# Five expert widths, rows turned ahead of each unit, other output banks, and a loop of two on TensorE

### What does this kernel compute?

```python
cap = max(1, int(CAP_FACTOR * N * K / E))        # 640 rows for each of 32 experts
w, idx = _gate(xf, wg)
fe = idx.reshape(-1)
oh = jax.nn.one_hot(fe, E, dtype=jnp.int32)
pos = (jnp.cumsum(oh, axis=0) * oh).sum(-1) - 1
keep = pos < cap                                  # rows past the 640th are dropped
...
xe = xp[buf_tok].reshape(E, cap, DIM)
h = jax.nn.silu(jnp.einsum('ecd,edh->ech', xe, w1)) * jnp.einsum('ecd,edh->ech', xe, w3)
out = jnp.einsum('ech,ehd->ecd', h, w2) * buf_w.reshape(E, cap, 1)
y = jnp.zeros((N + 1, DIM), x.dtype).at[buf_tok].add(out.reshape(E * cap, DIM))[:N]
z = jax.nn.silu(xf @ sw1) * (xf @ sw3) @ sw2
return (y + z).reshape(shape)
```

### Which lines change?

`WIDTHS` becomes 384, 448, 512, 576, 640. A last tile of output rows may then have 64 rows. A chunk of the next expert's rows is turned ahead of each chunk of hidden units, not behind it, and ScalarE and VectorE split it before they work on that chunk. The output tiles go in order 0 to 4, to banks 6, 7, 4, 5, 3 whatever the width. On TensorE the two halves of a wide expert's chunk are no longer written out but are a loop of two, whose output bank and rows come from the loop's register. The first expert's rows have a buffer of their own. VectorE splits the second of the next expert's weights two output tiles in, not one.

```diff
 ST = CAP // P
-WIDTHS = [CAP - i * P for i in range(2, -1, -1)]
+WIDTHS = [CAP - i * P // 2 for i in range(4, -1, -1)]
 NW = len(WIDTHS) - 1
...
-
-LEAVE = [4, 3, 0, 1, 2]
...
                             raw=[at(f"w_raw{m}", 8 * m, [P, C, D]) for m in range(3)],
-                            xe=at("xe", 24, [P, ST, D]))
+                            xe=[at(f"xe{u}", 24 + 10 * u, [P, ST, D]) for u in range(2)])
         e = {"xT": tuple(at(f"xeT_{part}", kb, [P, 2, C, CAP], F32R) for part, kb in (("hi", 52), ("lo", 72))),
...
             pool.indirect_dma_start(
-                out=self.xe[:, t, :], out_offset=None, in_=self.xn_dram,
+                out=self.xe[min(e, 1)][:, t, :], out_offset=None, in_=self.xn_dram,
                 in_offset=bass.IndirectOffsetOnAxis(ap=self.slots[:, e % E, t, 0:1], axis=0)
...
         block = ctx.enter_context(nc.Block())
-        TURN = 6
+        TURN, O_BANKS = 6, (6, 7, 4, 5, 3)
...
-        def o_banks(width):
-            return [4, 5, 0, 1, 2] if width > 512 else [2, 3, 4, 5]
-
...
             tiles = -(-width // P)
-            order = [t for t in LEAVE if t < tiles]
-            return [(n, t, min(P, width - t * P), 1 if n else ST + 1 - tiles) for n, t in enumerate(order)]
+            return [(t, min(P, width - t * P), 1 if t < tiles - 1 else ST - t) for t in range(tiles)]
...
         def _(pool):
-            pool.wait_ge(s["turned"], C)
             ahead.gather(pool, 1)
...
                     ahead.gather(pool, e + 2)
-                for n, t in enumerate(LEAVE):
-                    pool.wait_ge(s["o_ready"], ST * (e + 1) + n + 1)
+                for t in range(ST):
+                    pool.wait_ge(s["o_ready"], ST * (e + 1) + t + 1)
                     pool.indirect_dma_start(
...
         def _(pe):
-            def turn(c, bank):
+            def turn(xe, c, bank):
                 for t in range(ST):
...
             for c in range(C):
-                turn(c, 2 * c)
+                turn(xe[0], c, 2 * c)
...
             def expert(e, width):
-                units = units_of(width)
-                by, per_turn = 2 * C // len(units), len(units) // C
                 now = bass.ds(e & 1, 1)
-                for n, (hc, cut) in enumerate(units):
-                    if n == 0:
-                        pe.wait_ge(s["xT_split"], e * C + C)
-                        pe.wait_ge(s["o_ready"], e * ST + ST - 1)
-                    elif n == 1:
-                        pe.wait_ge(s["o_ready"], e * ST + ST)
-                    elif n >= 3:
-                        pe.wait_ge(s["gated"], e * (2 * C) + by * (n - 2))
+                halves = len(units_of(width)) // C
+                part = width // halves
+
+                def products(hc, bank, cut):
+
                     for m in range(2):
-                        if n == 0:
+                        if hc == 0 and halves == 1:
                             pe.wait_ge(raw_split[m], e + 1)
                         for d in range(C):
-                            mm = matmul(pe, ps[:, 2 * (n % 3) + m, 0:cut.stop - cut.start],
-                                        tuple(w[:, d, hc * P:(hc + 1) * P] for w in W[m]),
+                            mm = matmul(pe, ps[:, bank(m), 0:part], tuple(w[:, d, hc * P:(hc + 1) * P] for w in W[m]),
                                         tuple(x[:, now, d, cut].rearrange("p a n -> p (a n)") for x in xT),
                                         d == 0, d == C - 1)
-                    mm.then_inc(s["h_made"], by)
-                    if n % per_turn == per_turn - 1:
-                        c = n // per_turn
-                        if c == 0:
-                            pe.wait_ge(gathered, e * (16 * ST) + 32 * ST)
-                        pe.wait_ge(s["xT_split"], e * C + C + c)
-                        turn(c, TURN)
-                banks, tiles = o_banks(width), tiles_of(width)
-
-                def o_part(n, t, rows, hc):
-                    return matmul(pe, ps[0:rows, banks[n], :], tuple(g[:, hc, t * P:t * P + rows] for g in gs),
+                    mm.then_inc(s["h_made"], 2 // halves)
+
+                for hc in range(C):
+                    if hc == 0:
+                        pe.wait_ge(gathered, e * (16 * ST) + 32 * ST)
+                        pe.wait_ge(s["o_ready"], e * ST + 2)
+                    pe.wait_ge(s["xT_split"], e * C + C + hc)
+                    turn(xe[1], hc, TURN)
+                    if halves == 1:
+                        if hc == 1:
+                            pe.wait_ge(s["o_ready"], e * ST + ST)
+                        elif hc == 3:
+                            pe.wait_ge(s["gated"], e * (2 * C) + 2)
+                        products(hc, lambda m: 2 * (hc % 3) + m, slice(0, part))
+                        continue
+                    first, second = 2 * (2 * hc % 3), 2 * ((2 * hc + 1) % 3)
+                    with pe.Fori(0, 2) as h:
+                        if hc == 0:
+                            for m in range(2):
+                                pe.wait_ge(raw_split[m], e + 1)
+                            pe.wait_ge(s["o_ready"], e * ST + ST - 1 + h)
+                        else:
+                            pe.wait_ge(s["gated"], e * (2 * C) + 2 * hc - 1)
+                        pair = h * second + (1 - h) * first
+                        products(hc, lambda m: bass.ds(pair + m, 1), bass.ds(h * part, part))
+                tiles = tiles_of(width)
+
+                def o_part(t, rows, hc):
+                    return matmul(pe, ps[0:rows, O_BANKS[t], :], tuple(g[:, hc, t * P:t * P + rows] for g in gs),
                                   tuple(w[:, hc, :] for w in W[2]), hc == 0, hc == C - 1)
...
                 pe.wait_ge(raw_split[2], e + 1)
+                pe.wait_ge(s["xT_split"], e * C + 2 * C)
                 pe.wait_ge(s["g_split"], e * (2 * C) + 2 * C - 2)
-                for n, t, rows, stands_for in tiles[:2]:
+                for t, rows, stands_for in tiles[:2]:
                     for hc in range(C - 1):
-                        o_part(n, t, rows, hc)
+                        o_part(t, rows, hc)
                 pe.wait_ge(s["g_split"], e * (2 * C) + 2 * C)
-                for n, t, rows, stands_for in tiles[:2]:
-                    o_part(n, t, rows, C - 1).then_inc(s["o_made"], stands_for)
-                for n, t, rows, stands_for in tiles[2:]:
+                for t, rows, stands_for in tiles[:2]:
+                    o_part(t, rows, C - 1).then_inc(s["o_made"], stands_for)
+                for t, rows, stands_for in tiles[2:]:
                     for hc in range(C):
-                        mm = o_part(n, t, rows, hc)
+                        mm = o_part(t, rows, hc)
                     mm.then_inc(s["o_made"], stands_for)
...
                     w = cut.stop - cut.start
+                    if n % per_turn == 0:
+                        c = n // per_turn
+                        act.wait_ge(s["turned"], e * C + C + c + 1)
+                        act.copy(xT[0][:, following, c, :].rearrange("p a n -> p (a n)"),
+                                 ps[:, TURN:TURN + 2, :].rearrange("p k n -> p (k n)")[:, 0:CAP]
+                                 ).then_inc(s["xT_hi"], 1)
                     act.wait_ge(s["h_made"], e * (2 * C) + by * (n + 1))
...
                         ahead.split_hi(act, e, 2)
-                    if n % per_turn == per_turn - 1:
-                        c = n // per_turn
-                        act.wait_ge(s["turned"], e * C + C + c + 1)
-                        act.copy(xT[0][:, following, c, :].rearrange("p a n -> p (a n)"),
-                                 ps[:, TURN:TURN + 2, :].rearrange("p k n -> p (k n)")[:, 0:CAP]
-                                 ).then_inc(s["xT_hi"], 1)
                 for m in range(2):
...
                     w = cut.stop - cut.start
+                    if n % per_turn == 0:
+                        c = n // per_turn
+                        dve.wait_ge(s["xT_hi"], e * C + C + c + 1)
+                        dve.tensor_tensor(xT[1][:, following, c, :].rearrange("p a n -> p (a n)"),
+                                          ps[:, TURN:TURN + 2, :].rearrange("p k n -> p (k n)")[:, 0:CAP],
+                                          xT[0][:, following, c, :].bitcast(F32).rearrange("p a n -> p (a n)"),
+                                          ALU.subtract).then_inc(s["xT_split"], 1)
                     dve.wait_ge(s["silu_made"], e * (2 * C) + by * (n + 1))
...
                         ahead.split_lo(dve, e, 2)
-                    if n % per_turn == per_turn - 1:
-                        c = n // per_turn
-                        dve.wait_ge(s["xT_hi"], e * C + C + c + 1)
-                        dve.tensor_tensor(xT[1][:, following, c, :].rearrange("p a n -> p (a n)"),
-                                          ps[:, TURN:TURN + 2, :].rearrange("p k n -> p (k n)")[:, 0:CAP],
```

(12 more changed lines are left out.)

### What does the profiler show before the change?

How to read it: one execution, slowest core, us unless ns; L and a number is a source line. 1 busy time by engine, 2 the same in 40 slices (tenths; PEclk the granted TensorE clock), 3 DMA queues, 4 the chain that set the end, 5 groups by cost and what they waited for, 6 DMA issues and landing times. The chain is left out here.

```text
span 2647.9 us, 31192 instructions
## 1 busy us (share of the span) xinstructions
PE 2515.6 (95%) x11384; PEld 1863.8 (70%) x11384; DVE 1268.3 (48%) x2321; ACT 711.6 (27%) x1089; POOL 799.0 (30%) x766
## 2 busy tenths in 40 slices
PE   7999999999899998999989999989999999999997
PEld 5454545455454545777768779888899788998986
DVE  2144544462636444664543554444545454545544
ACT  0121212122121212122222333333333333333332
POOL 1200111212030301111034443454444545345343
PEclk9999999999999999999999999999999999999998
DMA  4101001010101011141444555454554555455452
GB/s 168 34 16 66 14 32 48 17 64 16 64 17 64 17 64 64 64 141 53 172 131 148 177 159 173 166 172 139 169 174 146 181 168 184 134 171 181 136 193 90
DMA packets 133930, 290.49 MB, mean 110 GB/s; under 512 B 25063, under 2 KB 25063, under 8 KB 131809
## 3 DMA queue, kind: packets, MB, share of 16 engines
q1 hardware_dynamic: 89536, 181.91, 20.1%
q0 software_dynamic: 44320, 107.64, 13.0%
HBM read 233.54 MB, written 77.10 MB: 117 GB/s over the span
## 5 line engine op out<-in xcount | busy, mean ns | idle before, releaser
L63 PE MATMUL ps_exp<-xeT_hi,ew_hi 128*128 x1472 | 501.1, 340 | 18.0 <-DVE yo L1508 11.8
L65 PE MATMUL ps_exp<-xeT_hi,ew_lo 128*128 x1472 | 491.3, 334 | 0.0
L64 PE MATMUL ps_exp<-xeT_lo,ew_hi 128*128 x1472 | 490.7, 333 | 0.0
L316 POOL DMA_INDIRECT xe<-xn,slots x165 | 234.6, 1422 | 485.0 <-PE ps_exp L1377 439.0
L63 PEld LDWEIGHTS ps_exp<-xeT_hi,ew_hi 128*128 128x128 f32 x1472 | 279.3, 190 | 37.4 <-issue 25.5
L65 PEld LDWEIGHTS ps_exp<-xeT_hi,ew_lo 128*128 128x128 f32 x1472 | 278.9, 189 | 13.2
L64 PEld LDWEIGHTS ps_exp<-xeT_lo,ew_hi 128*128 128x128 f32 x1472 | 279.4, 190 | 12.1
L1482 DVE TENSOR_TENSOR gate_e<-ps_exp,sil_e 128x320 f32<-128x320 f32 (+2 forms) x184 | 100.3, 545 | 389.6 <-ACT sil_e L1449 389.6
L269 POOL TENSOR_SCALAR veps<-mv 128x4 f32<-128x4 f32 x32 | 15.1, 471 | 863.1 <-DVE mv L282 863.1
L1449 ACT ACTIVATE sil_e<-ps_exp 128x320 f32<-128x320 f32 (+2 forms) x184 | 88.7, 482 | 657.3 <-PE ps_exp L65 592.7
L850 PE MATMUL ps_att<-V,probsT 128*128 128x512 f32 x544 | 253.7, 609 | 4.5 <-ACT probsT L941 4.1
(11 more groups left out here) (192 smaller groups left out, 3639.8 us busy)
## 6 DMA issues: line engine op xcount, KB each, us to landing
w_raw<-in_L_ffn_w SPq DMA_DIRECT2D x98, 1024.0 KB, 5.3
XN<-in_x SPq DMA_DIRECT2D x8, 1024.0 KB, 5.3
T<-in_x SPq DMA_DIRECT2D x8, 1024.0 KB, 5.2
x<-A SPq DMA_DIRECT2D x8, 1024.0 KB, 4.2
xn<-H SPq DMA_DIRECT2D x8, 1024.0 KB, 4.3
xn2T<-T SPq DMA_DIRECT2D x8, 1024.0 KB, 4.3
xT<-xn2T SPq DMA_DIRECT2D x8, 1024.0 KB, 10.4
x1t<-x SPq DMA_DIRECT2D x8, 1024.0 KB, 6.1
```

The costliest lines, as they stand in the source:

```text
L63: pe.matmul(out, lhsT[0], rhs[0], start=start, stop=False)
L64: pe.matmul(out, lhsT[0], rhs[1], start=False, stop=False)
L65: return pe.matmul(out, lhsT[1], rhs[0], start=False, stop=stop)
L316: pool.indirect_dma_start(out=self.xe[:, t, :], out_offset=None, in_=self.xn_dram, in_offset=bass.IndirectOffsetOnAxis(ap=self.slots[:, e ...
```

### How fast was the old version?

| | before |
|---|---|
| time, median of 3 runs | 2651.99 us (2648.57 to 2654.05) |
| profiled execution, its own time | 2649.65 us |
| span of the profile | 2647.9 us |
| mean granted clock of TensorE | 0.982 |
| TensorE busy | 2515.6 us, 95% of the span |
| VectorE busy | 1268.3 us, 48% |
| GpSimd busy | 799.0 us, 30% |
| ScalarE busy | 711.6 us, 27% |
| TensorE busy between 1390 and 2630 us | 1196.26 of 1240 us |

### Did it help?

Run time went up by 3.7%.

| | before | after |
|---|---|---|
| time, median of 6 runs each | 2651.46 us (2648.55 to 2654.05) | 2750.68 us (2739.01 to 2759.11) |
| ratio, 95% interval | | 1.0371 (1.0343 to 1.0399) |
| profiled execution, its own time | 2649.65 us | 2739.01 us |
| span; mean granted clock of TensorE | 2647.9 us; 0.982 | 2737.3 us; 0.966 |
| TensorE idle in "issue", expert half | 3.9 us, once | 93.9 us, 21 times |

The kernel became 3.7% slower. The two profiled executions differ by 89.4 us. The profiled execution after is the fastest of its six runs; the others, up to 2759.11 us, have a lower mean granted clock, down to 0.960. The pages before and after show what q8, the queue that fetches the engines' instructions, moved (packets, MB, share), and the page after has the unit's gate in five shapes in place of three.

A forecast was written before the change was run, and what follows sets the result against it. The prediction took TensorE as the limit in the expert half. Widths -21, row waits +3, output tiles -12, code +8 and loop ends +5 summed to -17 us, giving 2635 us, range 2608 to 2674.

The forecast's parts named there:

- The cost of code: First 512-wide expert's 3.9 us issue wait on TensorE, taken for its code; two more widths to cost about 8 us.
- The width saving: TensorE's expert matmuls: 64 rows fewer save 2.6 us an expert; four experts of each new width, 21 us.
- The waits for rows: TensorE's 27.4 us in 18 waits for the rows' low part stay; narrower units give back about 3 us.
- The waits for output tiles: TensorE's 11.8 us of waits for output tiles go, because the first unit's banks no longer hold output.
- The loop of two: On TensorE, 112 added loop ends at 0.05 us each, charged as 5 us.
- The way to a slower kernel: TensorE's sequencer can't run ahead through short loops; 0.4 us idle per loop end, 45 us, 2675 us; chance of slower 0.21.

### Why was the prediction wrong?

The main cause: five versions of an expert make TensorE's program for one turn of the expert loop too long to be held, and TensorE stops until the code that it branches to has been fetched. In the profiled executions its idle time in "issue" (nothing that a semaphore shows) rose from 3.9 us in one stop to 93.9 us in 21, and the queue that fetches instructions, q8, moved 84 packets in the expert half against 5 before; each of the 12 stops of 3.9 us or more has at least one of them under way in it. Seven kernels and the one before fall into two groups, up to 608 and from 852 matmuls written out in TensorE's expert part (a loop's body counts once). Widths, output banks, the loop of two, the place of the turns, the branches and the other engines' code were each varied and don't split them so. The number of versions with code on TensorE does, three against five; no run holds that number and changes the amount of code across the border.

| kernel | versions on TensorE, run | matmuls written out | q8 packets | issue idle, us | time, us |
|---|---|---|---|---|---|
| the change at three widths | 3, 3 | 512 | 44 | 5.3 | 2662.1 |
| three versions on TensorE, five on the others | 3, 3 | 512 | 44 | 5.7 | 2657.79 |
| two of five never reached and left empty on TensorE | 3, 3 | 512 | 44 | 5.6 | 2660.57 |
| before | 3, 3 | 608 | 42 | 3.9 | 2651.46 |
| two of five never reached | 5, 3 | 852 | 102 | 74.6 | 2737.03 |
| the change | 5, 5 | 852 | 121 | 93.9 | 2750.68 |
| five versions, rows rounded up to three widths | 5, 5 | 852 | 120 | 99.2 | 2770.65 |
| before with five widths | 5, 5 | 1044 | 135 | 95.1 | 2756.95 |

The Trainium skill, page "Runtime: NRT & Kernel Launch", section "Instruction fetch mechanics", says that each engine's instruction memory is a FIFO refilled in blocks of 16 KiB, for TensorE 128 KiB or 2048 instructions, and that "Branching breaks sequential prefetch." The traces agree with the block (0.69 MB in 42 packets is 16.4 KB each) and with the stall at branches. They don't agree with a cost at every taken branch out of two blocks, which the same section also names: with three versions, 588 matmuls and as many weight loads in the loop, it turned 32 times with 3.9 us of stops and 5 packets in all. The 832 matmuls and 832 weight loads inside the changed loop, 1664 instructions, would still fit into the page's 2048, by an estimate from its figure, with room for some 380 others; how many others the program has was not counted, and the runs show only that this loop was fetched again and again. The border lies between 608 and 852 matmuls written out, and no run here places it closer.

Point by point:

- **The cost of code, the step that failed.** The prediction read the one stop of 3.9 us at the first 512-wide expert as a charge paid once for each version, and so put two more versions at 8 us. That the stop is code being fetched was right (a packet of q8 is under way in it too), but the prediction didn't ask how often it would come back. There were stops in 21 places, 90 us more than before in place of 8.
- **What follows each stop.** The prediction had no term for the clock. After one stop of 5.5 us the granted clock was 0.50, the 1.2 GHz level, for 5.5 us, and 512-wide matmuls came every 0.43 us instead of 0.23. The Trainium skill, page "TensorE: Matmul & The Clock Gate", section "Part 1: The HAM clock gate", has the same two levels and the fall behind idle time. TensorE was busy for 1206.42 us in the expert half against 1204.58 before, with some 26 us less of columns, so slower matmuls took about 28 us. Two kernels with the very same matmuls, three versions in one and five in the other, measure the same cost: TensorE was busy for 1209.22 us in the first and 1235.97 in the second.
- **The width saving was right in kind and a little small.** It assumed eight experts with 64 rows fewer, four of each kind; there are ten (six at 576, four at 448). At the forecast 2.6 us each that is 26 us, not 21. One expert that went from 640 rows to 576 took 43.27 us from its first gate to the next expert's, against 46.20 before.
- **The waits for rows stayed, as forecast**: 27.4 us before, 28.9 after, in 18 waits each; the 3 us that narrower units were to give back there came to 1.5. The split of w2 still stands ahead of the rows' split.
- **The waits for output tiles didn't all go.** The prediction let all 11.8 us go, as the first unit's banks no longer hold output. They fell from 11.8 to 3.3 us, but some were only covered by the stops: with the change at three widths, where only 5.3 us of stops are left, they are 9.9 us in 7 waits. The first pass of the loop of two waits until all output tiles but one are taken, and as an expert at 384 counts its last tile for three and one at 512 for two, a wide expert behind either waits for that last tile: 1.9 us each in four places and 0.8 us in three, in the kernel at three widths.
- **The loop of two costs nothing visible, as forecast but for the 5 us charged for it.** In wide experts that follow one another the turns of two chunks stand 7.58 us apart in both kernels (1950.27 and 1957.85 us before, 1987.27 and 1994.85 us after). The way to a slower kernel that the prediction named, 0.4 us at each loop end, is not what happened; it had the side right and the cause wrong.
- **A cost at the start was missed.** TensorE now turns the second expert's rows ahead of the first unit, and had to wait 7.8 us for their gather. From the first turn to the first gate it took 12.0 us before and 19.0 after.

The wait in question, the first expert's, in the timeline after:

```profile
1387.25 0.95 POOL L314 DMA_INDIRECT xe<-xn,slots  x1 [0.30 <-issue]
...
1393.47 1.32 PE L1370 MATMUL ps_exp<-ident,xe 128*128 128x128 f32 x5 [7.80 <-DMA xe<-xn,slots]
```

The sum of the profiled executions: from the first gate to the first gate of the last expert 1212.4 us before and 1298.9 after, 86.4 us more. Stops give +90, columns -26, output tiles -8.5, rows +1.5, together 57; the 29 us left over go to the lower clock, and the 28 us read from TensorE's busy time bear that out. The start adds 5.0 us (the first turn came 2.0 us earlier) and the end takes off 2.0; with the 86.4 that is 89.4. The medians of the two kernels lie 99.2 us apart; the other 10 us are not accounted for here.

The other parts of the change bring no gain without the widths either: at three widths the kernel took 2662.1 us, ratio 1.0046 (1.0029 to 1.0063). In its profile it takes 7.2 us longer than the kernel before from the first turn to the first gate, 5.1 us longer from there to the last expert's first gate, and 2.0 us less at the end. In the 5.1 us TensorE's stops are 5.3 us against 3.9, and its busy time for the same matmuls is 1209.22 us against 1204.58; the rest was not followed up.

### What carries over to other kernels?

Before adding a version to a program that branches, count the instructions of one turn of the outer loop on each engine, bodies that hardly ever or never run among them, and look at the packets of the instruction queue: 42 against 121 here told it at once. A single "issue" stop at a first visit may be a cost that is paid once, or the first of many; whether the whole loop stays held decides it, and the packets of that queue after the first turns of the loop show it (from 1445 us to the end none in the kernel before, with three versions, and 79 in the changed one, with five). When a finer split is wanted, it has to come without more code on the engine that sets the pace; widths chosen inside one version are a way that was not tried here.

### What did the runs show of the hardware that was not expected?

- Code that is never reached costs time: two unreached bodies on TensorE brought 74.6 us of stops and 2737.03 us, and with them empty, branches kept, it was 5.6 us and 2660.57 us. That fetching runs on into the code behind the version being run and pushes the loop's start out would explain why the stops came on leaving the version just ahead of the unreached ones; this is argued and was not shown, and it doesn't explain the two stops of 4.3 and 3.4 us on entering that version.
- More code past the border cost little more: 1044 matmuls written out gave 95.1 us of stops and 135 packets, 852 gave 93.9 us and 121.
- Five versions on VectorE and ScalarE slowed nothing: with three on TensorE alone the kernels had 5.7 and 5.6 us of stops and took 2657.79 and 2660.57 us, against 2662.1 with three on every engine.
- A stop on TensorE costs more than its own length: behind one of 5.5 us the clock was granted at 0.50 for 5.5 us, and with the same matmuls the kernel with 99.2 us of stops kept TensorE busy 26.8 us longer than the one with 5.3 us.
